# Layer 1's edge softmax: scores kept in rows of steps, and a running maximum handed between rows by three levels of TensorE transposes

## What was changed

The turned scores now stay on the chip as `val[p, c*128 + e]`: row p holds 13 pieces of 128 consecutive edges, piece c being step c*128 + p. ScalarE copies them out of PSUM, in place of VectorE. The marks are loaded in the same order, in pieces of 512 bytes where before each partition read one run of 6,656 bytes. A scan along a row starts afresh at each piece, since the mark at its first edge is set to FAR. The running maximum goes between pieces by three levels: the last values of all pieces are turned to 13 rows of 128 (TensorE), scanned, their last values turned to one row of 13, scanned, and brought back to 13 rows by a product with 1.0; the 13 rows are scanned again from there, turned back to 128 x 13, and put into the first edge of each piece before the second scan. After the exponential TensorE turns the tile directly. The store and load of scores, the store and load of weights, and the four small transfers each way no longer exist, nor do the four tensors in device memory that held them.

```diff
@@ edge_softmax, VectorE
-                for j in range(CHUNKS):
-                    v.wait_ge(s_ps, j + 1)
-                    nc.vector.tensor_copy(rows[:, j, :], bank(j)[:, 0:P]).then_inc(s_free, 1)
+            nc.vector.memset(one[:, :], 1.0)
+            for i in range(2):
+                link(nc.vector.memset(chunk_run[i][:, :], FAR))
             v.wait_ge(s_in, 48)
-            v.wait_ge(s_val, 32 if score is not None else 16)
...
+            for i, marks in enumerate((start, end)):
+                first = P - 1 if i else 0
+                link(nc.vector.tensor_reduce(tail[i][:, 0, :], rows(marks), AX.X, ALU.min))
+                link(nc.vector.tensor_copy(first_mark[i][:, :], rows(marks)[:, :, first]))
+                link(nc.vector.memset(rows(marks)[:, :, first:first + 1], FAR))
+            v.wait_ge(s_free, CHUNKS)
+            link(nc.vector.tensor_tensor(val[:, :], val[:, :], mine[:, :], ALU.mult))
+            link(nc.vector.tensor_scalar(mine[:, :], mine[:, :], 1.0, -FAR, ALU.subtract, ALU.mult))
+            link(nc.vector.tensor_tensor(val[:, :], val[:, :], mine[:, :], ALU.add))
+            link(nc.vector.tensor_copy(own_first[:, :], rows(val)[:, :, 0]))
             for i, (marks, src, out) in enumerate(((start, val, fwd), (end, fwd, both))):
...
-                link(scan(FAR))
-                edge = 0 if i else STEPS - 1
-                link(nc.vector.tensor_reduce(tail[i][:, 0:1], marks[:, :], AX.X, ALU.min))
-                link(nc.vector.tensor_copy(tail[i][:, 1:2], out[:, edge:edge + 1]))
-                at["tail", i] = link.n
-                v.wait_ge(s_t, 64 * i + 32)
-                into = carry_row[i][:, P - 1::-1] if i else carry_row[i][:, 1:P + 1]
-                link(nc.vector.tensor_tensor_scan(out=into, data0=tail_row[i][:, 0, way],
-                                                  data1=tail_row[i][:, 1, way], initial=FAR,
-                                                  op0=ALU.add, op1=ALU.max))
-                at["carry", i] = link.n
-                v.wait_ge(s_t, 64 * i + 64)
-                link(scan(carry[i][:, 0:1]))
+                link(scan())
+                nc.vector.tensor_copy(tail[i][:, 1, :], rows(out)[:, :, last]).then_inc(s_tail, 1)
+                v.wait_ge(s_steps, i + 1)
+                link(nc.vector.tensor_copy(steps[i][:, :, :],
+                                           m.ps[0][0][0:CHUNKS, 0:2 * P].rearrange("c (f p) -> c f p", f=2)))
...
+                link(steps_scan(FAR))
+                link(nc.vector.tensor_reduce(chunk_tail[i][:, 0:1], steps[i][:, 0, :], AX.X, ALU.min))
+                nc.vector.tensor_copy(chunk_tail[i][:, 1:2], run[i][:, ends_at:ends_at + 1]).then_inc(s_ctail, 1)
+                v.wait_ge(s_chunks, i + 1)
+                link(nc.vector.tensor_copy(chunks[i][:, :, :],
+                                           m.ps[0][1][0:1, 0:2 * CHUNKS].rearrange("o (f c) -> o f c", f=2)))
...
+                nc.vector.tensor_tensor_scan(
+                    out=across, data0=chunks[i][:, 0, way], data1=chunks[i][:, 1, way], initial=FAR,
+                    op0=ALU.add, op1=ALU.max).then_inc(s_crun, 1)
+                v.wait_ge(s_into, i + 1)
+                link(nc.vector.tensor_copy(into_chunk[i][:, :], m.ps[0][2][0:CHUNKS, 0:1]))
+                enters = P if i else 0
+                nc.vector.tensor_copy(run[i][:, enters:enters + 1], into_chunk[i][:, :])
+                steps_scan(into_chunk[i][:, 0:1]).then_inc(s_run, 1)
+                v.wait_ge(s_carry, i + 1)
+                link(nc.vector.tensor_tensor(into_step[:, :], m.ps[0][3][:, 0:CHUNKS], first_mark[i][:, :], ALU.add))
+                link(nc.vector.tensor_tensor(rows(src)[:, :, first], rows(src)[:, :, first], into_step[:, :], ALU.max))
+                link(scan())
+            link(nc.vector.tensor_copy(rows(val)[:, :, 0], own_first[:, :]))
...
@@ SyncE
-                sp.dma_start(t[:, :], run(d)).then_inc(s_in, 16)
+                sp.dma_start(rows(t), d.rearrange("(c p e) -> p c e", p=P, e=P)).then_inc(s_in, 16)
-                sp.dma_start(m.d_score.rearrange("(c p e) -> p c e", p=P, e=P), rows[:, :, :]).then_inc(s_val, 16)
...
-                sp.dma_start(val[:, :], run(m.d_score)).then_inc(s_val, 16)
...
-                    sp.dma_start(m.d_tail[i].rearrange("a (p o) -> p a o", o=1), tail[i][:, :].unsqueeze(2)).then_inc(s_t, 16)
...
-                    sp.dma_start(tail_row[i][:, :, :], m.d_tail[i:i + 1]).then_inc(s_t, 16)
...
-                    sp.dma_start(m.d_carry[i:i + 1], carry_row[i][:, i:P + i]).then_inc(s_t, 16)
...
-                    sp.dma_start(carry[i][:, :], m.d_carry[i].rearrange("(p o) -> p o", o=1)).then_inc(s_t, 16)
-            sp.wait_ge(s_e, 1)
-            sp.dma_start(run(m.d_weight), val[:, :]).then_inc(s_w, 16)
-            sp.wait_ge(s_w, 16)
-            sp.dma_start(rows[:, :, :], m.d_weight.rearrange("(c p e) -> p c e", p=P, e=P)).then_inc(s_r, 16)
@@ ScalarE
-            act.wait_ge(s_v, at["arg"])
+            for j in range(CHUNKS):
+                act.wait_ge(s_ps, j + 1)
+                nc.scalar.copy(rows(val)[:, j, :], bank(j)[:, 0:P]).then_inc(s_free, 1)
+            act.wait_ge(s_arg, 1)
             nc.scalar.activation(val[:, :], val[:, :], ACT.Exp).then_inc(s_e, 1)
@@ TensorE
+            for i in range(2):
+                pe.wait_ge(s_tail, i + 1)
+                for f in range(2):
+                    last = nc.tensor.transpose(m.ps[0][0][0:CHUNKS, f * P:(f + 1) * P], tail[i][:, f, :],
+                                               m.ident[:, :])
+                last.then_inc(s_steps, 1)
+                pe.wait_ge(s_ctail, i + 1)
+                for f in range(2):
+                    last = nc.tensor.transpose(m.ps[0][1][0:1, f * CHUNKS:(f + 1) * CHUNKS], chunk_tail[i][:, f:f + 1],
+                                               m.ident[0:CHUNKS, 0:CHUNKS])
+                last.then_inc(s_chunks, 1)
+                pe.wait_ge(s_crun, i + 1)
+                nc.tensor.matmul(m.ps[0][2][0:CHUNKS, 0:1], chunk_run[i][:, i:CHUNKS + i], one[:, :],
+                                 start=True, stop=True).then_inc(s_into, 1)
+                pe.wait_ge(s_run, i + 1)
+                nc.tensor.transpose(m.ps[0][3][:, 0:CHUNKS], run[i][:, i:P + i],
+                                    m.ident[0:CHUNKS, 0:CHUNKS]).then_inc(s_carry, 1)
+            pe.wait_ge(s_e, 1)
             for j in range(CHUNKS):
                 if j >= 8:
-                    pe.wait_ge(s_free, base + j - 7)
-                nc.tensor.transpose(bank(j)[:, 0:P], rows[:, j, :], m.ident[:, :]).then_inc(s_ps, 1)
+                    pe.wait_ge(s_free, CHUNKS + j - 7)
+                nc.tensor.transpose(bank(j)[:, 0:P], rows(val)[:, j, :], m.ident[:, :]).then_inc(s_w, 1)
@@ build
-        m.d_score = dr("d_score", (STEPS * P,))
-        m.d_weight = dr("d_weight", (STEPS * P,))
-        m.d_tail = dr("d_tail", (2, 2, P))
-        m.d_carry = dr("d_carry", (2, P))
```

More of the change, by code:

```diff
@@ L723, in _, with edge_softmax @@
                 nc.tensor.transpose(m.ps[a][2][0:CHUNKS, 0:P], src[:, :], m.ident[:, :]).then_inc(s_ps, 1)
-def edge_softmax(nc, m, tag, dest, score=None, floor=None):
+def edge_softmax(nc, m, tag, dest, score, floor):
     with ExitStack() as ctx:
         sb = lambda name, shape, dt=fp32: ctx.enter_context(nc.sbuf_tensor(tag + name, shape, dt))
[L732 to L746, removed]
@@ new lines, in edge_softmax @@
+        val, fwd, both, start, end, mine = (sb(n, [P, STEPS]) for n in ("val", "fwd", "both", "start", "end", "mine"))
+        tail = [sb(f"tail{i}", [P, 2, CHUNKS]) for i in range(2)]
+        first_mark = [sb(f"first_mark{i}", [P, CHUNKS]) for i in range(2)]
+        own_first = sb("own_first", [P, CHUNKS])
+        steps = [sb(f"step_tails{i}", [CHUNKS, 2, P]) for i in range(2)]
+        run = [sb(f"step_run{i}", [CHUNKS, P + 1]) for i in range(2)]
+        chunk_tail = [sb(f"chunk_tail{i}", [CHUNKS, 2]) for i in range(2)]
@@ new lines, in edge_softmax @@
+        chunks = [sb(f"chunk_tails{i}", [1, 2, CHUNKS]) for i in range(2)]
+        chunk_run = [sb(f"chunk_run{i}", [1, CHUNKS + 1]) for i in range(2)]
+        into_chunk = [sb(f"into_chunk{i}", [CHUNKS, 1]) for i in range(2)]
+        into_step = sb("into_step", [P, CHUNKS])
+        one = sb("one", [1, 1])
+        (s_ps, s_free, s_in, s_v, s_tail, s_steps, s_ctail, s_chunks, s_crun, s_into, s_run, s_carry, s_arg, s_e,
+         s_w) = (m.sem(tag + n) for n in
+                 ("turned", "copied", "marks_in", "vec", "tails", "step_tails", "chunk_tail", "chunk_tails",
+                  "chunk_run", "into_chunk", "step_run", "into_step", "argument", "exp", "weights_turned"))
@@ L747, in edge_softmax @@
+        rows = lambda t: t[:, :].rearrange("p (c e) -> p c e", e=P)
         bank = lambda j: m.ps[j % 2][j // 2 % 4]
         block = ctx.enter_context(nc.Block())
-        at = {}
         @block.vector
@@ L753, in _ @@
```

(81 more changed lines are left out.)

## What the kernel has to compute

```python
def _L1_gnn_ref(x, edge_index, edge_attr, Wn, We, att_src, att_dst, att_edge):
    ...
    score = jax.nn.leaky_relu(s_src + s_dst + s_edge, negative_slope=0.2)
    max_per = jnp.maximum(jax.ops.segment_max(score, dst, num_segments=n), NEG)
    score_exp = jnp.exp(score - max_per[dst])
    denom = jax.ops.segment_sum(score_exp, dst, num_segments=n)
    alpha = score_exp / (denom[dst] + 1e-08)
    msg = (z[src] + e) * alpha[:, None]
    out = jax.ops.segment_sum(msg, dst, num_segments=n)
    return out + x
```

## The kernel as it stood

| | before |
|---|---|
| median of three runs | 9572.59 us (9567.66 to 9579.31) |
| the profiled execution's own time | 9577.19 us |
| its span | 9575.4 us |
| busy: TensorE / its weight loads / VectorE | 80% / 72% / 70% |
| busy: GpSimd / ScalarE | 55% / 29% |
| first instruction of the softmax's block | 4797.45 us |
| last copy of weights ends | 4887.02 us |

### Its profile

One profiled execution on the slowest core, in us unless ns is written; L12 is line 12 of the kernel. 1 busy time (PEld: TensorE's weight loads), 2 busy tenths in 40 slices (PEclk: granted clock), 3 DMA queues, 4 the chain that ended last, 5 costly groups with the idle time before them and its releaser, 6 DMA issues. The chain is left out here.

```text
span 9575.4 us, 238056 instructions
## 1 busy us (share of the span) xinstructions
PE 7694.8 (80%) x57908; PEld 6931.7 (72%) x57909; DVE 6697.5 (70%) x21652; ACT 2774.4 (29%) x9024; POOL 5308.3 (55%) x5451
## 2 busy tenths in 40 slices
PE   0058888888477777777758879999996999999998
PEld 0047777777366666666647779999994999999997
DVE  5368888888688888888879933333334777777776
ACT  0035555555233333333312200000001333333332
POOL 3667777777277777777736500000003777777775
PEclk7589999999699999999979989999996999999999
DMA  3222222222277777778734367777772555555554
GB/s 108 88 69 58 57 58 58 57 58 59 59 243 244 243 243 239 242 244 245 240 99 118 105 235 293 292 294 295 293 271 73 127 126 125 125 125 124 125 125 95
DMA packets 1260623, 1526.40 MB, mean 159 GB/s; under 512 B 655927, under 2 KB 877545, under 8 KB 1259659
## 3 DMA queue, kind: packets, MB, share of 16 engines
q1 hardware_dynamic: 1011581, 1170.82, 37.3%
q0 software_dynamic: 189072, 284.89, 14.1%
q10 hardware_dynamic: 59904, 69.89, 2.1%
HBM read 1087.74 MB, written 437.13 MB: 159 GB/s over the span
## 5 line engine op out<-in xcount | busy, mean ns | idle before, releaser
L988 POOL DMA_INDIRECT l3rows<-table,l3idx x1664 | 1599.5, 961 | 2419.6 <-ACT l3columns L971 1854.5
L1747 POOL DMA_INDIRECT node_rows<-table,l1idx x1664 | 1617.4, 972 | 723.5 <-issue 505.9
L988 POOL DMA_INDIRECT l0rows<-x,l0idx x1456 | 1451.0, 997 | 486.5 <-issue 438.9
L1683 PE MATMUL psum<-l1place_rows,l1lane_rows 128*128 128x196 f32 x6656 | 1513.6, 375 | 0.1
L1593 DVE TENSOR_SCALAR l1lane_rows<-iota,l1columns 128x128 f32<-128x128 f32 x3328 | 1203.4, 362 | 193.7 <-PE psum L1683 188.6
L1683 PEld LDWEIGHTS psum<-l1place_rows,l1lane_rows 128*128 128x128 f32 x6656 | 1152.5, 206 | 99.2 <-issue 24.9
L1594 DVE TENSOR_SCALAR l1place_rows<-l1codes,l1columns 128x196 f32<-128x196 f32 x3328 | 1075.5, 323 | 0.0
L1728 ACT COPY acc<-psum 128x392 f32 x1664 | 716.3, 492 | 1069.0 <-PE psum L1683 933.8
L944 DVE TENSOR_TENSOR acc<-acc,psum 128x128 f32 (+1 forms) x3328 | 842.6, 253 | 229.7 <-PE psum L2118 5.4
L1681 PE MATMUL psum<-l1zeros 128*128 128x1 bf16 x1664 | 289.7, 174 | 605.8 <-DVE l1place_rows L1594 324.7
L2139 ACT ACTIVATE l3relu<-psum,b_edge 128x512 f32<-128x512 f32 x416 | 285.9, 687 | 1529.3 <-PE psum L2083 1529.3
(11 more groups left out here) (394 smaller groups left out, 16172.0 us busy)
## 6 DMA issues: line engine op xcount, KB each, us to landing
dr_adj<-d_adj SPq DMA_DIRECT2D x147, 3136.0 KB
d_adj<-acc SPq DMA_DIRECT2D x832, 392.0 KB
d_rows<-node_rows ACTq DMA_DIRECT2D x416, 164.0 KB
l1s_rows<-d_rows SPq DMA_DIRECT2D x416, 164.0 KB
l0dist<-d_ew SPq DMA_DIRECT2D x416, 128.0 KB
l1dst_all<-d_dst SPq DMA_DIRECT2D x104, 512.0 KB
l3dst_all<-d_dst SPq DMA_DIRECT2D x416, 128.0 KB
l3pre<-ea SPq DMA_DIRECT2D x1664, 32.0 KB
```

What stands on the lines that cost most here:

```text
L988: nc.gpsimd.indirect_dma_start(g[:, q, k, 0:cols], None, table, bass.IndirectOffsetOnAxis(ap=idx[:, q, k:k + 1], axis=0)).then_inc(gathere ...
L1683: last = nc.tensor.matmul(m.psum[:, bass.ds(up_to(at[2 + k], 5 * 512 + WCOLS), WCOLS)], lane[:, e, k, :], spot[:, e, k, :], start=False, s ...
L1747: nc.gpsimd.indirect_dma_start(rows[:, q, k, 0:D + 2], None, m.table1, bass.IndirectOffsetOnAxis(ap=idx[:, h, at:at + 1], axis=0)).then_in ...
```

## On the chip

New time over old: 0.9964, so close to no change.

| | before | after |
|---|---|---|
| median time | 9574.36 us (8 runs, 9556.85 to 9579.31) | 9536.16 us (8 runs, 9527.71 to 9545.19) |
| ratio, 95% interval | | 0.9964 (0.9954 to 0.9973) |
| span of the profiled execution | 9575.4 us | 9530.1 us |
| block of the softmax | 4797.45 to 4887.02, 89.6 us | 4786.42 to 4840.47, 54.1 us |

The kernel became 38 us faster by the medians; the ratio, which is formed otherwise, gives 34 us, with an interval of about 26 to 44 us. The block is 35.5 us shorter. The two profiled spans differ by 45.3 us: 11.0 us are there before the block begins (4797.45 against 4786.42), and behind it the kernel after takes 1.2 us more (4689.6 against 4688.4). The experiments come back to both.

A forecast was written before the change was run, and what follows sets the result against it. The block was taken as one chain, mostly VectorE and TensorE waiting for transfers through device memory, no engine full. Savings of 1 + 23.5 + 8.4 = 33 us off 9572.6 gave 9540 us, range 9527 to 9555.

The forecast's parts named there:

- The two ways: Forward and backward scans of the softmax block: 49.55 us before, 26.0 us after, so 23.5 us saved.
- the turn through TensorE: In each hand-over of the maximum: four transposes or products with both crossings, 0.7 us each, 2.8 us for four.
- the small operations of VectorE: In each hand-over: two short scans at 0.41 us and ten smaller operations near 0.2 us, 2.9 us together.
- The front: Block start to first long scan: only marks must land, near 4809; two reductions move ahead; scan near 4819, 1 us saved.
- The end: From the exponential's end to the transposes: 8.6 us of store and load go, two tiny copies cost 0.2 us.
- The strongest other way: Long loops behind the block: moved table addresses and code make them 1% longer, giving 9587 us; slower has chance 0.03.

## Afterwards

### Why the prediction was right

The prediction gave 9540 us, a range of 9527 to 9555, and a sum of 33 us: 1 in front of the first long scan, 23.5 in the two ways of the maximum, 8.4 after the exponential. The kernel took 9536.16 us against 9574.36, 38 us less by the medians and 34 us by the ratio of 0.9964, with an interval of about 26 to 44.

**The main cause is that the block of the softmax is one chain in which almost nothing overlaps, and that the change took out transfers through device memory, which VectorE and TensorE waited for, with short turns through TensorE in place of some of them.** The block fell from 89.6 to 54.1 us. A hand-over below means passing the running maximum from the end of one stretch of edges to the start of the next; there is one in each of the two ways, forwards and backwards. With only the small transfers of the two hand-overs left out of the kernel before, its block fell to 60.3 us and its time by 28.0 us (ratio 0.9971, 0.9960 to 0.9983, or about 16 to 38 us). The time followed the block there, with everything else in place.

**The two ways.** Forecast: four long scans stay, and each hand-over costs 5.7 us. Measured: 24.2 us instead of 49.55, 25.3 saved where 23.5 were forecast. The hand-over takes 4.72 us; with both left out of the kernel after, the block fell by 9.4 us, twice that. The term that was mis-sized is the turn through TensorE: estimated at 0.7 us for each of four, it made VectorE wait 0.70, 0.29, 0.29 and 0.37 us. Only the first, with two transposes that read 128 partitions each, is that long; the others read 13 partitions or fewer. The estimate of 2.9 us for the small operations of VectorE (2.8 by its own terms) was close: 4.72 less 1.65 leaves 3.07.

What a hand-over through memory cost can be read off the timeline of before:

```profile
4825.63 0.37 SPq L811 DMA_DIRECT2D d_tail<-w_tail  x1
4833.69 0.28 SPq L813 DMA_DIRECT2D w_tail_row<-d_tail  x1
...
4837.31 0.22 SPq L815 DMA_DIRECT2D d_carry<-w_carry_row  x1
4838.39 0.35 SPq L817 DMA_DIRECT2D w_carry<-d_carry  x1
4840.45 3.68 DVE L770 TENSOR_TENSOR_SCAN w_fwd<-w_start,w_carry,w_val 128x1664 f32<-128x1664 f32 x1 [3.16 <-DMA w_carry<-d_carry]
...
4849.93 0.39 SPq L811 DMA_DIRECT2D d_tail<-w_tail  x1
4859.32 0.23 SPq L813 DMA_DIRECT2D w_tail_row<-d_tail  x1
4862.11 0.41 DVE L780 TENSOR_TENSOR_SCAN w_carry_row<-w_tail_row 1x128 f32<-1x128 f32 x1 [12.21 <-DMA w_tail_row<-d_tail]
...
4865.70 3.68 DVE L770 TENSOR_TENSOR_SCAN w_both<-w_end,w_carry,w_fwd 128x1664 f32<-128x1664 f32 x1 [3.18 <-DMA w_carry<-d_carry]
```

VectorE waited 11.27 and 12.21 us for a store and a load of 256 values, and 3.16 and 3.18 us for a store and a load of 128. The dearest single part was the store of one pair of values per partition: issued at 4825.63 and 4849.93, its load could be issued only at 4833.69 and 4859.32, 8.1 and 9.4 us later. The store of a row of 128 values from one partition took 1.1 us by the same reading (4837.31 to 4838.39), and the load of one value into each of 128 partitions 2.1 us (4838.39 to 4840.45), so small pieces alone do not make a transfer that slow; what does is not shown. The Trainium skill, page "DMA: Bandwidth & Descriptors", section "Anatomy of one DMA — SWDGE (gpsimd) path", puts a fixed cost of about 2.0 us on a transfer issued by GpSimd, mostly the receipt of its last byte. The transfers here were issued by SyncE. The 3.2 us for a store and a load together are below twice that figure, and the 8.1 us are far above it, so here the rows decide and not the fixed cost.

**The front.** This is the stretch up to the first long scan. Forecast: the marks land near 4809 us, 11.6 us after the block's first instruction, two reductions move in front, the scan starts near 4819, and 1 us is saved. Measured: 1.7 us saved. The forecast's own terms (4809, 5.36 us of old work, two reductions of 1.89 us) add up to 4818, not 4819; in the kernel after the marks landed after 11.1 us, and from there to the scan were 9.7 us. Before, VectorE's wait of 13.70 us was for the store and load of the scores, behind the three loads of marks; after, it waits 10.79 us for the marks alone. That it is no shorter has a cause that the forecast did not price: the marks now come in pieces of 512 bytes, at about 290 GB/s. What the store and load of the scores cost was read from the timelines only; no run changed them alone. Loaded in runs of 6,656 bytes, with nothing else changed, they came at 414 to 430 GB/s where the profile's slices were full, the wait was 8.44 us and the block 2.3 us shorter. The same page of the Trainium skill, section "Specifications", gives 512 bytes as the least transfer for full line rate; in this trace 512 bytes did not reach the rate of the long runs, and the measurement decides.

**The end.** This is the stretch from the exponential to the last transposes. Forecast: 8.6 us of store and load go, less 0.2 us. Measured: TensorE starts 0.05 us after the exponential instead of 8.6, and 8.5 us are saved. With a store and a load of the weights put back into the kernel after, in pieces of 512 bytes both ways, the transposes again waited 9.6 us and the block grew from 54.1 to 63.6 us. That kernel took 20.4 us less than before (interval about 12 to 30), where the blocks differ by 26.0.

**The strongest other way.** The forecast named moved tensors and moved code, which might lengthen the loops behind the block by 1%. Nothing of the kind showed: from the end of the block to the end of the span were 4688.4 us before and 4689.6 after, and 4687.3 to 4690.0 us in all eight traces, whatever the kernel. In front of the block the first pair of traces differs by 11 us in favour of the kernel after, which the forecast had no term for. It lies in the loop of layer 0, whose gathers took 997 ns in the mean before and 989 after, with a median of 944 ns in both. The eight traces have this loop from 1877 to 1941 us, the same kernel giving 1877.3 in one execution and 1932.5 in another. In a second pair of the two unchanged kernels the loop was again shorter after, by 8.9 us, while the main loop of layer 1 was 9.8 us longer; and of four variants on one chip those without the four tensors had the longest loops of layer 0. So these 11 us are not shown to belong to the change, nor is it excluded. Why more gathers are long in one execution than in another stays open.

Measured a second time, the change brought 27.3 us (ratio 0.9969, 0.9959 to 0.9980), where the first runs gave 38.2. The block's 33.7 to 35.5 us lie in both intervals, so the block accounts for the gain as far as these runs resolve it; a true effect of several microseconds outside it, either way, is not excluded. The mechanism and the sum of 33 us are what the runs bear out. That the median came within 4 us of the forecast's 9540 is in part luck: the gain is known to about 9 us, and the medians of the two pairs put it 11 us apart.

### What to carry to other kernels

Where a stage is one chain between two barriers, add up its waits for transfers. Here the time followed the block within the intervals: 28.0 us for 29.3 off the block, 20.4 for 26.0, 27.3 for 33.7 and 38.2 for 35.5, each with an interval of 9 to 11 us to either side, at 0.4% of a 9.6 ms program. Passing the maximum on cost 4.7 us in four turns through TensorE with a dozen small operations, against 15 to 16 us through device memory. When a layout change cuts a load into shorter pieces, price the load again, since the stage may now wait for it alone.

### What was not expected of the hardware

A store of two 4-byte values from each of 128 partitions held up the load behind it for 7.7 to 9.4 us in the two traces of the kernel before, while the store of 128 values from one partition took 1.1 us. Loads in pieces of 512 bytes ran at about 290 GB/s, and in runs of 6,656 bytes at 414 to 430 GB/s. The indirect gathers of layer 0 have a median of 944 or 945 ns in all eight traces but a mean from 989 to 1033 ns, because 308 to 407 of the 1,456 take longer than 1 us. This moves the loop by up to 64 us (1877.3 to 1941.4), more than the whole change brings.
